# Edge stage of a graph network: three-part sums and degree factors turned by transposes and added on VectorE

### What does this kernel compute?

```python
h = jnp.maximum(_layernorm(x, axis=-1), 0.0)
xs, xd = (x[src], x[dst])

def reflection(a, b):
    h = jax.nn.relu(jnp.concatenate([a, b], axis=1) @ W1.T + b1)
    return h @ W2.T + b2
...
F_s = householder(reflection(xs, xd))
F_d = householder(reflection(xd, xs))
L_sd = -jnp.einsum('eki,ekj->eij', F_s, F_d)
...
deg_inv_sqrt = 1.0 / jnp.sqrt(jnp.maximum(deg, 1e-05))
coef = deg_inv_sqrt[src] * deg_inv_sqrt[dst]
msg_s = coef[:, None] * jnp.einsum('eij,ej->ei', L_sd, xd)
msg_d = coef[:, None] * jnp.einsum('eji,ej->ei', L_sd, xs)
out = x - jnp.zeros_like(x).at[src].add(msg_s) - jnp.zeros_like(x).at[dst].add(msg_d)
return jax.nn.relu(out)
```

### What was edited?

The three parts of a gathered row were laid out part by part, 18 columns each (16 features, two degree factors). Now the six degree columns come first, then three times 16 features. With that, the degree factors of the other end are six neighbouring rows of `rowT`: TensorE transposes them, and VectorE adds three parts where it copied a finished sum. In the same way `turn_sums` transposes all 48 rows of a sum, and VectorE adds the three parts, where TensorE added them by a product with three stacked identities and ScalarE copied the result. The two small constant matrices and their six loads go. In the stage ahead, each cut into parts becomes two instructions, one for the degree columns and one for the features.

```diff
@@ phase_rows2, gpsimd
-                pool.tensor_tensor(left[:, :, :], row[h][:, :, 0:FD], part[h][:, :, 0:FD], ALU.subtract).then_inc(cut, 1)
+                pool.tensor_tensor(left[:, :, D0:FD], row[h][:, :, D0:FD], part[h][:, :, 0:2], ALU.subtract)
+                pool.tensor_tensor(left[:, :, 0:D0], row[h][:, :, 0:D0], part[h][:, :, 6:6 + D0], ALU.subtract).then_inc(cut, 1)
                 pool.wait_ge(cut, 2 * k + 1)
-                pool.tensor_copy(part[h][:, :, FD:2 * FD], left[:, :, :]).then_inc(cut, 1)
+                pool.tensor_copy(part[h][:, :, 2:4], left[:, :, D0:FD])
+                pool.tensor_copy(part[h][:, :, 6 + D0:6 + 2 * D0], left[:, :, 0:D0]).then_inc(cut, 1)
                 pool.wait_ge(cut, 2 * k + 2)
-                pool.tensor_tensor(part[h][:, :, 2 * FD:3 * FD], left[:, :, :], part[h][:, :, FD:2 * FD], ALU.subtract).then_inc(parts_ready, 1)
+                pool.tensor_tensor(part[h][:, :, 4:6], left[:, :, D0:FD], part[h][:, :, 2:4], ALU.subtract)
+                pool.tensor_tensor(part[h][:, :, 6 + 2 * D0:6 + 3 * D0], left[:, :, 0:D0], part[h][:, :, 6 + D0:6 + 2 * D0], ALU.subtract).then_inc(parts_ready, 1)
...
@@ phase_rows2, scalar
-                nc.scalar.activation(part[h][:, :, 0:FD], row[h][:, :, 0:FD], ACT.Copy).then_inc(first_ready, 1)
+                nc.scalar.activation(part[h][:, :, 0:2], row[h][:, :, D0:FD], ACT.Copy)
+                nc.scalar.activation(part[h][:, :, 6:6 + D0], row[h][:, :, 0:D0], ACT.Copy).then_inc(first_ready, 1)
...
@@ phase_meet
-        psF = ctx.enter_context(nc.psum_tensor("g_psF", [P, 8, D0], F32))
+        psF = ctx.enter_context(nc.psum_tensor("g_psF", [P, 8, 3 * D0], F32))
...
-        psO = psB[:, 256:256 + BK * 2].rearrange("p (b f) -> p b f", f=2)
+        psO = psB[:, 256:256 + BK * 6].rearrange("p (b f) -> p b f", f=6)
...
@@ sync
-            for j in range(3):
-                at = ENDS + FD * j + D0
-                sp.dma_start(choose[at:at + 2, :], K["ident"][0:2, 0:2], allow_slow_non_contiguous=True).then_inc(small_ready, 16)
-                sp.dma_start(ident3[D0 * j:D0 * (j + 1), :], K["ident"][0:D0, 0:D0]).then_inc(small_ready, 16)
...
@@ tensor, second_product
-                    t.matmul(psO[:, b, :], rowT[k % 3][:, b, :], choose[:, :], start=True, stop=True)
+                    t.transpose(psO[:, b, :], rowT[k % 3][ENDS:ENDS + 6, b, :], K["ident"][ENDS:ENDS + 6, ENDS:ENDS + 6])
...
@@ tensor, turn_sums
-                    last = t.matmul(psF[:, s, :], at[:, s, :], ident3[:, :], start=True, stop=True)
+                    last = t.transpose(psF[:, s, :], at[:, s, :], K["ident"][0:3 * D0, 0:3 * D0])
...
@@ scalar
-                if k >= 6:
-                    m = k - 6
-                    act.wait_ge(turned_ps, m + 1)
-                    nc.scalar.activation(F["acc"][:, m * 8:(m + 1) * 8, :], psF[:, :, :], ACT.Copy).then_inc(acc_ready, 1)
...
@@ vector, reflect
-                v.tensor_copy(oth[:, :, :], psO)
+                v.tensor_reduce(oth[:, :, :], psO.rearrange("p b (j a) -> p b a j", a=2), AX, ALU.add)
...
@@ vector
+            def whole_sums(k):
+                dve.wait_ge(turned_ps, k + 1)
+                v.tensor_reduce(F["acc"][:, k * 8:(k + 1) * 8, :], psF[:, :, :].rearrange("p s (j f) -> p s f j", f=D0), AX, ALU.add).then_inc(acc_ready, 1)
+
             picks(0)
-            for k in range(G + 3):
+            for k in range(G + 6):
                 if k + 1 < G:
                     picks(k + 1)
                 if 2 <= k < G + 2:
                     hots(k - 2)
-                if k >= 3:
+                if k >= 6:
+                    whole_sums(k - 6)
+                if 3 <= k < G + 3:
                     reflect(k - 3)
```

More of the change, by code:

```diff
@@ L490, in _ @@
             for j in range(3):
-                load(K["w_meet"][ENDS + FD * j:ENDS + FD * j + D0, 0:HID], other)
-                load(K["w_meet"][ENDS + FD * j:ENDS + FD * j + D0, HID:P], own)
+                at = ENDS + 6 + D0 * j
+                load(K["w_meet"][at:at + D0, 0:HID], other)
+                load(K["w_meet"][at:at + D0, HID:P], own)
             n += 8
@@ L2161, in phase_meet @@
         hot = [sb(f"hot{h}", [P, BK, 172], BF16) for h in range(3)]
-        choose = sb("choose", [MW, 2], F32)
-        ident3 = sb("ident3", [3 * D0, D0], F32)
         other = [sb(f"other{h}", [P, BK, 2], F32) for h in range(2)]
@@ L2184, in phase_meet @@
         keys_ready = [sem(f"keys_ready{h}") for h in range(3)]
-        reread = sem("reread"); zeroed = sem("zeroed"); small_ready = sem("small_ready")
+        reread = sem("reread"); zeroed = sem("zeroed")
         step = sem("step"); pick_ready = sem("pick_ready")
@@ L2275, in turn_sums @@
                 for s in range(8):
-                    last = t.matmul(psF[:, s, :], at[:, s, :], ident3[:, :], start=True, stop=True)
+                    last = t.transpose(psF[:, s, :], at[:, s, :], K["ident"][0:3 * D0, 0:3 * D0])
                 last.then_inc(turned_ps, 1)
-            pe.wait_ge(small_ready, 96)
             for k in range(G + 6):
@@ L2325, in _ @@
                 v.memset(far[h][:, :, 0:ENDS], 0.0)
-            v.memset(choose[:, :], 0.0).then_inc(zeroed, 1)
+            v.memset(coef[:, :], 0.0).then_inc(zeroed, 1)
             def picks(k):
```

### Where does the old version spend its time?

How to read it: one execution, slowest core, us unless ns; L and a number is a source line. 1 busy time by engine, 2 the same in 40 slices (tenths; PEclk the granted TensorE clock), 3 DMA queues, 4 the chain that set the end, 5 groups by cost and what they waited for, 6 DMA issues and landing times. The chain is left out here.

```text
span 6482.8 us, 87343 instructions
## 1 busy us (share of the span) xinstructions
PE 5083.0 (78%) x29848; PEld 4277.5 (66%) x29848; DVE 3944.1 (61%) x11388; ACT 2759.2 (43%) x5888; POOL 2464.9 (38%) x2490
## 2 busy tenths in 40 slices
PE   0542089999999998877777777886778769999996
PEld 0431067777777777866776666665666657888884
DVE  4999634444444343662225888887888886666663
ACT  0011011111111111323445767776777766766674
POOL 1001723333333330100005666656666646555551
PEclk9999999999999999669998988888988989999997
DMA  3001831111111110223334554544455543333331
GB/s 71 1 2 40 138 29 24 23 24 23 24 23 24 23 23 23 83 74 107 114 114 135 157 152 151 154 148 142 153 153 155 154 144 96 100 100 99 99 99 43
DMA packets 560762, 557.25 MB, mean 86 GB/s; under 512 B 307533, under 2 KB 455927, under 8 KB 560119
## 3 DMA queue, kind: packets, MB, share of 16 engines
q1 hardware_dynamic: 471351, 415.31, 22.0%
q0 software_dynamic: 76160, 125.42, 9.4%
q10 hardware_dynamic: 12768, 10.44, 0.5%
HBM read 354.35 MB, written 204.17 MB: 86 GB/s over the span
## 5 line engine op out<-in xcount | busy, mean ns | idle before, releaser
L2843 POOL DMA_INDIRECT l_row<-scratch_xa,fast_rho_i x1176 | 1149.3, 977 | 1401.8 <-POOLq L136 622.0
L2939 ACT ACTIVATE l_norm<-l_pre,l_mean 128x128 f32<-128x128 f32 x2352 | 937.1, 481 | 138.8 <-DVE l_mean L3011 138.8
L2224 POOL DMA_INDIRECT g_row<-scratch_rows,fast_src_i x588 | 556.0, 946 | 1102.3 <-DVE g_mid L2367 946.0
L2861 PE MATMUL l_psY<-l_diag,l_xt 128*128 128x128 f32 x4704 | 656.2, 299 | 211.5 <-DMA l_xt<-scratch_xb 108.4
L2857 PE MATMUL l_psY<-l_hot,l_row 128*128 128x171 f32 (+1 forms) x3528 | 634.0, 333 | 238.1 <-DVE l_hot L2984 160.7
L2861 PEld LDWEIGHTS l_psY<-l_diag,l_xt 128*128 128x128 f32 x4704 | 621.9, 211 | 247.0 <-issue 228.7
L2857 PEld LDWEIGHTS l_psY<-l_hot,l_row 128*128 128x128 f32 x3528 | 580.8, 207 | 303.0 <-DVE l_hot L2984 179.4
L2843 POOL DMA_INDIRECT l_row<-scratch_xb,fast_rho_i x588 | 588.1, 1000 | 356.8 <-issue 162.9
L2872 PE MATMUL l_psO<-k_w_conv,l_yT 128*128 128x128 f32 x4704 | 698.1, 293 | 0.0
L2872 PEld LDWEIGHTS l_psO<-k_w_conv,l_yT 128*128 128x128 f32 x4704 | 585.6, 196 | 141.9 <-issue 141.9
L2995 DVE TENSOR_TENSOR l_pre<-l_psO,l_xt 128x1024 f32<-128x1024 f32 x294 | 358.8, 1220 | 471.7 <-PE l_psO L2872 471.5
(11 more groups left out here) (334 smaller groups left out, 9026.2 us busy)
## 6 DMA issues: line engine op xcount, KB each, us to landing
l_xt<-scratch_xa SPq DMA_DIRECT2D x196, 512.0 KB, 4.3
scratch_xa<-f_xo SPq DMA_DIRECT2D x98, 512.0 KB
scratch_xb<-l_xo SPq DMA_DIRECT2D x98, 512.0 KB
l_xt<-scratch_xb SPq DMA_DIRECT2D x98, 512.0 KB, 5.3
scratch_xa<-l_xo SPq DMA_DIRECT2D x98, 512.0 KB
g_keyb<-scratch_keyrow SPq DMA_DIRECT2D x98, 192.0 KB, 3.8
l_row<-scratch_xa,fast_rho_i POOLq DMA_INDIRECT x1176
scratch_ends<-q_part SPq DMA_DIRECT2D x14, 756.0 KB, 3.8
```

What stands on the lines that cost most here:

```text
L2224: pool.indirect_dma_start(row[h][:, b, :], None, T["rows"][:, :], bass.IndirectOffsetOnAxis(ap=F["src_i"][:, c:c + 1], axis=0)).then_inc(r ...
L2843: pool.indirect_dma_start(row[h][:, b, :], None, T[old][:, :], bass.IndirectOffsetOnAxis(ap=F["rho_i"][:, s:s + 1], axis=0)).then_inc(rows ...
L2861: last = t.matmul(y[:, s * P:(s + 1) * P], xt[k % 3][:, s, :], diag[h][:, s, :], start=False, stop=s % 4 == 3, skip_group_check=True)
L2939: last = nc.scalar.activation(norm[h][:, s, :], pre[h][:, s, :], ACT.Identity, bias=mn[:, 1, s:s + 1], scale=mn[:, 5, s:s + 1])
```

### How fast was the old version?

| | before |
|---|---|
| median of three runs | 6479.49 us (6468.05 to 6482.52) |
| profiled execution, its own time | 6484.71 us |
| its span | 6482.8 us |
| TensorE matmuls busy, over the span | 5083.0 us (78%) |
| VectorE busy | 3944.1 us (61%) |
| ScalarE busy | 2759.2 us (43%) |
| GpSimd busy | 2464.9 us (38%) |
| products of `turn_sums` (L2276) | 1568, 390.2 us busy |
| products of `second_product` that end in its vectors (L2258) | 1176, 361.3 us busy |

### What was expected?

The prediction took the edge stage to be bound by TensorE: 3.4 us saved less 1.5 us of waiting, 1.9 us in 98 groups, about 190 us. It forecast 6290 us, between 6170 and 6350, with faster at 0.9.

### What happened to the run time?

The edit saved 3.0% of the run time.

| | before | after |
|---|---|---|
| median of four runs | 6475.01 us | 6279.66 us (6271.06 to 6301.36) |
| ratio to before, 95% interval | | 0.9703 (0.9676 to 0.9731) |
| span of the profiled execution | 6482.8 us | 6277.1 us |
| first product of the edge stage to its last turn of the sums | 839.3 to 2514.0 us | 824.9 to 2329.4 us |

The kernel became 195 us faster. The spans of the two profiled executions differ by 205.7 us. Of that, 170.2 us lie inside the edge stage (1674.7 us became 1504.5 us), 14.4 us ahead of it, and 11.5 us in the node stage behind it (from its first transpose to the first of the encoder: 394.2 us, then 382.7 us). The remaining 9.6 us are spread over stages whose code is unchanged; runs of one kernel differ by as much (6468.05 to 6482.52 us before).

What follows compares the result with a forecast made beforehand.

Steps and rivals of the forecast that it cites:

- the turn of the sums: Edge stage: eight transposes at 1.7 us replace sixteen TensorE instructions at 3.98 us, saving 2.0 to 2.3 us a group.
- The wait: Edge stage: TensorE would stand about 1.5 us in every group until VectorE, behind picks and one-hots, frees psF.
- The degree factors: Edge stage, second product: six degree products become one instruction each, saving six times 0.21 us, 1.3 us a group.
- The sum: Edge stage: 3.4 us saved less 1.5 us given back, 1.9 us in 98 groups, about 190 us.
- What was counted as nil: Six small loads saved ahead of the first group; row stage's extra GpSimd and ScalarE instructions cost about as much: nil.
- The clock: Edge stage: TensorE busy for every microsecond of a 400 us stretch, at a granted clock of 1.00.

### Why was the prediction right in its time and not in its terms?

The forecast was 6290 us, 190 us less; the measured time is 6279.66 us, 195 us less. The kind of account was right: in the edge stage TensorE set the pace, work taken from it came out of the time, and a new wait for VectorE gave part of it back. The sizes of the terms were off in both directions, and the errors cancelled.

- **The main cause: the turn of the sums.** Sixteen instructions of small fp32 products became eight transposes, and the time that they held TensorE fell from 3.91 to 1.01 us in each of 98 groups. With this half of the change alone, the rows' new order with it, the kernel took 6321.64 us, 0.976 of before. The prediction put the saving at 2.0 to 2.3 us. That step was mis-sized: it took a transpose at up to 0.25 us from full ones of 128 moving columns and allowed a little for the 48 here; one took 0.13 us.
- **The wait.** The prediction said that TensorE would stand about 1.5 us a group until VectorE, behind the 0/1 matrices that it builds in the same turn (its picks and one-hots), had emptied the PSUM tile. It stood 1.53 us, and the way from the sum products to the turn grew by 1.6 us. That this is a cost of the order alone was shown by moving VectorE's adding to the start of its turn: the step fell from 15.38 to 13.81 us and the time to 6143.12 us.
- **The degree factors.** This is the step that failed. The prediction let six instructions go at 0.21 us each, 1.3 us a group; 0.36 us went. It priced an instruction the same whatever stands beside it, and that does not hold here. A small transpose between two full products took 0.20 us, and the vector product behind it went from 0.43 to 0.57 us. With the six transposes put ahead of the six products they took 0.12 and 0.43 us, the time fell to 6170.8 us, and the saving that had been missed was there: 1.53 us a group against the kernel before. With this half of the change alone, in the order of the change, the kernel took 6423.58 us, 0.9907 of before; its step shrank by 0.36 us, some 35 us in all groups, and 12 us more lay ahead of the edge stage.
- **The sum.** 2.9 and 0.36 saved less 1.6 is 1.66 us a group, about 163 us, where the prediction had 1.9 us and about 190 us.
- **What was counted as nil.** The stage that cuts the rows into parts was expected to lose a little and gained some 11 us: a block of it took 9.48 in place of 10.29 us. The node stage, whose code is the same, was 11.5 us shorter. These made up most of what the sum lacked. That they did is luck: the prediction had no term for either.
- **The clock.** The prediction quoted a granted clock of 1.00 for the edge stage. By the durations told below the stage ran at the slow pace; no term of the sum used the 1.00, and the transposes that it took its price from ran at the slow pace too (seven full ones in 1.74 us; in a quick part of the node stage seven took 0.96 us).
- **What stays open.** Why a transpose and a product in turns cost more than in two groups was not settled below the order itself. The records fit a weight load that isn't begun ahead across such a switch: in the changed kernel the first transpose and its load both start at 1619.45, when the products before it are at their end, while in the kernel before the load for the first degree product started at 1716.47, 0.43 us ahead of it (1716.90). Whether it is the few rows or the transpose that stops the load was not tried. And the pace of the node stage's start, told below, has no shown cause.

### What carries over to other kernels?

When work moves to another engine, look at its place in that engine's turn, and not only at its length: 0.54 us on VectorE, off every path by its length, cost TensorE 1.6 us a group because it stood behind 1.7 us of picks and one-hots, and one moved block gave that back. Price an instruction with its neighbours: a small transpose and the full product behind it took 0.77 us in turns and 0.55 us in two groups. The two moves, the adding first and the transposes grouped, were not run together. A sum that comes out right is checked term by term in the trace before the next change is built on it.

### What did the runs show of the hardware that was not expected?

VectorE's subtraction of 896 elements a partition took 3.04 us when it ran beside GpSimd's subtraction and 1.10 us in the kernel after, where GpSimd copied rows beside it; that copy went from 0.56 to 1.44 us. Not all went VectorE's way: its division of 56 sums, which took 0.19 us, took 1.10 us beside GpSimd's last subtraction. The Trainium skill's page "Advanced Engine Details and Errata" (Mode Summary) says that VectorE's second port to SBUF is shared with GpSimd, and that GpSimd's instructions and VectorE's two-port instructions block each other. The trace agrees in that one of the two engines is held up in each case; whether this subtraction ran in a two-port mode no row shows. That the split of the parts moved most of the loss from VectorE, which set the block's pace, to GpSimd is argued from the two timelines and was not tried alone.

A transpose with weights of 6 rows stepped 0.12 us in a group of its like, one with 48 rows 0.13 us. The Trainium skill's page "TensorE: Matmul & The Clock Gate" (LDWEIGHTS) says that the time of a weight load goes by its columns and not by its rows; both had 128 columns. The trace agrees: among the transposes a load took 0.18 to 0.22 us with 6 rows and 0.20 us with 48, and among the fp32 products of the kernel before 0.33 us with 48, 118 and 128 rows.

The granted clock read 1.00 in the edge stage before, after and with the degree factors' half alone, and 0.50 there in the other three profiles, yet the same six sum products took 1.05 us in each. Where it read 1.00 it did so from the start of the span, and still over the first 58 us of the node stage in the kernel before, in which eight products took 1.75 us; where it read 0.50 it went to 1.00 when eight of these products took 0.98 us. So that 1.00 did not tell the pace. A known instruction tells it better: twelve fp32 products with 128-column weights took 2.77 us in the edge stage with the transposes grouped (0.23 us each), and of the same products in the node stage eight took 1.75 us in its slow part (0.22 us each) and 0.98 us in its quick one (0.12 us). By these durations the edge stage ran at the lower of the two levels, 1.2 GHz, in all of these runs, and the 0.50 of three profiles agrees. The window with the grouped order (granted clock 0.50):

```profile
core 0: us, PE busy (x) PEld busy (x) DVE busy (x) ACT busy (x) POOL busy (x), PEclk, DMA share, GB/s
1200.00:1600.00 400.00, 357.31 (x1522) 236.96 (x1522) 211.01 (x934) 76.38 (x84) 158.91 (x168) 0.50 0.19 28
```

The node stage starts at that lower pace and rises for the first time at one point or another. Its first products, before and then after, in the timeline of TensorE:

```profile
2537.38 3.78 PE L2529 MATMUL j_psH<-j_hT,j_w_both 128*128 128x128 f32 x16 [1.01 <-ACT j_hT L2573]
2542.51 2.06 PE L2529 MATMUL j_psH<-j_hT,j_w_both 128*128 128x128 f32 x8
...
2594.80 1.14 PE L2529 MATMUL j_psH<-j_hT,j_w_both 128*128 128x128 f32 x8
```

```profile
2352.77 3.58 PE L2529 MATMUL j_psH<-j_hT,j_w_both 128*128 128x128 f32 x16 [1.01 <-ACT j_hT L2573]
2357.00 1.14 PE L2529 MATMUL j_psH<-j_hT,j_w_both 128*128 128x128 f32 x8
```

Eight products took 1.14 us from 57 us into the stage before, and from 4 us into it after. With the sums' half alone the rise came as early as after (4 us), with the degree factors' half alone as late as before (57 us). In the four profiles in which transposes turn the sums the node stage took 382.7 to 384.2 us, in the two with products 394.2 and 395.0 us. So the 11.5 us of the node stage go with the way in which the stage before it turns its sums; by what means stays open.
